# Plain row writes for the first scatter into each sum, and PE's filling products in another order ahead of the router

## The chip, the cores and the metric

The kernel runs on one core of a Trainium2 chip. The metric is the device time of one execution in microseconds; the number before is the median of 3 executions. A profile of one further execution shows what each engine did. PE is the engine for matrix products, DVE, ACT and POOL are the vector, scalar and GpSimd engines, and SP issues most DMAs.

## The reference

The input x has 2 sequences of 1024 tokens with 128 features. A Mamba block (a scan over 1024 steps with 16 states) and a small MLP come first; what the change touches is the second half, a mixture of 8 experts in which each expert picks its tokens:

```
x  = x + layernorm(mamba_and_mlp(layernorm(x)))
xf = layernorm(x).reshape(2048, 128)
route_prob = softmax(xf @ Ws + bs).T              # 8 x 2048
route_vals, routes = top_k(route_prob, 256)       # 256 tokens for each expert
xin = xf[routes]                                  # 8 x 256 x 128
h   = gelu(xin @ W1 + b1)                         # 8 x 256 x 512
out = (h @ W2 + b2) * route_vals[..., None]
final = zeros(2048, 128).at[routes].add(out)      # a token may be in several experts
x  = x + layernorm(final)
```

Within one expert no token occurs twice; between experts tokens repeat.

## The kernel before

The program is written engine by engine, each with its own list of instructions, and semaphores order them. An engine works strictly through its list, so a wait holds all that stands behind it.

Tokens lie in 16 tiles of 128 rows, in four chunks c of four tiles. After the scan and the MLP, every chunk gets a layer norm whose result `xb[:, c]` is the experts' input. ACT makes it for chunks 0 and 1 (`third_norm`, L863), DVE for chunks 2 and 3 (`third_normed`, L1166). PE turns a chunk with four transposes (`turn_ffn_in(c)`, L1527), ACT copies the turned chunk out of PSUM (`take_ffn_in(c)`, L869), and PE multiplies it with the router's weights (`logits(c)`, L1533, 8 recorded products for a chunk). DVE adds the bias (L1174), and when all four chunks are there it takes the maximum, the softmax follows, and then ten rounds of counting find each expert's 256th largest probability (L1201 to L1230, with PE's counts at L1572). `warm_up(n)` (L1354) issues n products of 512 columns that nobody reads. Their one effect is that PE is busy.

The counting yields the list of tokens `idx` (L1293). From there POOL issues indirect DMAs, two for each expert, with 128 rows in each: `gather(e)` (L637) fetches an expert's token rows from `ffn_in_rows` in DRAM, 136 floats a row, and `scatter(e)` (L646) adds the expert's 256 result rows, 128 floats each, into one of two sums in DRAM, `ffn_sum_rows0` for even experts and `ffn_sum_rows1` for odd ones. Both sums were filled with zeros near the start (L539). POOL's order is gather 0 to 5, scatter 0, gather 6, scatter 1, gather 7, scatter 2 to 7. A scatter waits until its expert's result is ready (`s_expert_out`) and until the scatter before it into the same sum has landed (`s_scattered`).

For each expert PE turns the gathered rows (L1604), makes the first product (L1612), ACT makes the gelu (L919), PE the second product (L1621), and DVE adds b2 (L1306) and scales by the probability (L1310). The DVE step also waits for the landing of the scatter two experts back, because it writes the same buffer `ost[e % 2]`. In the end SP loads both sums (L492), DVE adds them and forms statistics, and the last layer norm is made and stored.

Of the kernel before, what the change touches and what calls it, by code (L numbers as in the profile page):

```python
# [5 lines left out]
ALU = mybir.AluOpType  # L6
# [18 lines left out]
def sandwich_kernel(nc, x, in_w_t, conv_w, conv_b, xp_w_t, dt_w_t, dt_b, a_log, d_skip, out_w_t,  # L25
# [4 lines left out]
    TAPS = conv_w.shape[1]  # L30
    R = dt_w_t.shape[0]
    E, _, F = w1.shape
    P = 128
    N = B * T
# [37 lines left out]
    SUMS = 2  # L72
    fin_dram = [nc.dram_tensor(f"ffn_sum_rows{i}", (N, DM), F32, kind="Internal").ap() for i in range(SUMS)]

    with ExitStack() as ctx:
# [3 lines left out]
        def sem(name):  # L79
            return ctx.enter_context(nc.semaphore(name))  # L80
# [70 lines left out]
        def lent(ring, at, *dims):  # L151
            n = 1
            for d in dims:
                n *= d
            names = " ".join(f"d{i}" for i in range(len(dims)))
            kw = {f"d{i}": d for i, d in enumerate(dims)}
            v = ring[:, at:at + n]
            return v.rearrange(f"p ({names}) -> p {names}", **kw) if len(dims) > 1 else v
# [61 lines left out]
        ost = [lent(DBf, XI + 2 * FK * KSEL + i * SH * DM, SH, DM) for i in range(2)]  # L220
# [17 lines left out]
        def x2_bank(c):  # L238

            return (1, 3, 0, 2)[c]  # L240
# [83 lines left out]
        s_scattered = [sem(f"scattered{i}") for i in range(SUMS)]  # L324
# [176 lines left out]
        def _(pool):  # L501
# [139 lines left out]
            def scatter(e):  # L641
                pool.wait_ge(s_expert_out, 2 + e + 1)

                pool.wait_ge(s_scattered[e % SUMS], CLEARED + (e // SUMS) * 32)
                for j in range(SH):
                    pool.indirect_dma_start(  # L646
                        out=fin_dram[e % SUMS][:, :], out_offset=bass.IndirectOffsetOnAxis(ap=idx[:, e, j:j + 1], axis=0),
                        in_=ost[e % 2][:, j, :], in_offset=None, compute_op=ALU.add).then_inc(s_scattered[e % SUMS], 16)

            pool.wait_ge(s_ffn_in_stored, 16 * NC)  # L650
            for i in range(SUMS):
# [3 lines left out]
            for e in range(E - 2):  # L655
                gather(e)
            scatter(0)
            gather(E - 2)
            scatter(1)
            gather(E - 1)  # L660
            for e in range(2, E):
                scatter(e)
# [687 lines left out]
        def _(pe):  # L1350
            def warm_up(n, to=7):

                for _ in range(n):
                    pe.matmul(PS[:, to, :], ones_b[:, :], ones_b[:, :].unsqueeze(1).broadcast_to([P, CH // P, P]),  # L1354
                              start=True, stop=True)
# [168 lines left out]
            def turn_ffn_in(c):  # L1524
                pe.wait_ge(*((s_ffn_in, c + 1) if c < HC else (s_ffn_in_on_vector, c - HC + 1)))
                for j in range(CT):
                    last = pe.transpose(PS[:, x2_bank(c), j * P:(j + 1) * P], xb[:, c, j, :], ident[:, :])  # L1527
                last.then_inc(s_ffn_in_turned, 1)

            def logits(c):  # L1530
                pe.wait_ge(s_ffn_in_t, c + 1)
                for j in range(CT):
                    last = pe.matmul(PS[:, NC + c, j * E:(j + 1) * E], xbT[:, c, j * P:(j + 1) * P], wsr[:, :],  # L1533
                                     start=True, stop=True)
                last.then_inc(s_logit_product, 1)
# [18 lines left out]
            turn_ffn_in(0)  # L1554
            warm_up(4)
            logits(0)
            turn_ffn_in(1)
            warm_up(4)
            logits(1)
            warm_up(8)  # L1560
            turn_ffn_in(2)
            turn_ffn_in(3)
            logits(2)
            logits(3)
# [32 lines left out]
            with pe.Fori(0, E // XP) as it:  # L1597
                e = it * XP
# [66 lines left out]
```

## Time and profile before

| what | us |
|---|---|
| median of 3 executions (412.51 to 414.33) | 412.62 |
| the profiled execution's own time | 410.05 |
| its span, first to last instruction | 408.2 |
| mean granted PE clock, as a share of full | 0.88 |

The profile gives, for the span, which engine was busy when, the chain of work that ended last, and each instruction with the wait ahead of it. Times of rows are microseconds from the start of the span; the mean of a group is in nanoseconds. Line numbers are those of the kernel printed above.

### The profile page before, as it was taken

What the parts mean: (1) busy time and instruction counts of PE and PEld (TensorE: products, weight loads), DVE (VectorE), ACT (ScalarE), POOL (GpSimd) and SP (SyncE); (2) the same over time, 40 slices, a digit from 0 to 9 for tenths busy, and PEclk for the clock granted to TensorE, in tenths of its full rate; (3) what the DMA queues carried; (4) which work ended last, traced back from release to release, by engine and by line L of the source; (5) the groups of instructions that cost most, each with busy time, mean ns of one, the idle gap of its engine ahead of it and who ended that gap; (6) DMA issues with size and microseconds to landing.
All of it is one profiled execution on the core that took longest, in us unless ns stands there. A gap on an engine that the chain in (4) does not pass through costs nothing.

```text
span 408.2 us, 3679 instructions
## 1 busy us (share of the span) xinstructions
PE 288.9 (71%) x1113; PEld 150.5 (37%) x1113; DVE 315.8 (77%) x493; ACT 176.9 (43%) x288; POOL 273.6 (67%) x161
## 2 busy tenths in 40 slices
PE   7899815869775674986955878996867757997000
PEld 3344202324231231632322333665633334977000
DVE  5979999999999999999999999458476750222145
ACT  2578894443444333364544336573340042533013
POOL 4932696999999999299999996127200007788723
PEclk9999865969899988898999889999898977999555
DMA  7389143235562656233555410000640002563553
GB/s 192 110 224 329 74 161 103 104 114 194 206 204 106 205 168 244 104 103 126 185 187 165 161 51 0 2 1 26 165 127 0 0 2 53 150 143 32 88 157 103
DMA packets 33212, 49.69 MB, mean 122 GB/s; under 512 B 5574, under 2 KB 22700, under 8 KB 33196
## 3 DMA queue, kind: packets, MB, share of 16 engines
q1 hardware_dynamic: 29772, 45.24, 34.1%
q0 software_dynamic: 3424, 4.26, 5.7%
q8 instruction: 6, 0.10, 0.1%
q14 instruction: 10, 0.08, 0.1%
HBM read 43.92 MB, written 5.57 MB: 121 GB/s over the span
## 4 chain that ended last, share of the span: by engine, by line
DVE 30%; POOL 25%; issue 20%; PE 11%; ACT 7%; POOLq 3%; DMA 2%; DVEq 1%; ACTq 0%
DVE PS L1082 9%; POOL DB L586 8%; POOL ffn_sum_rows L646 6%; POOL DB L561 5%; DVE PS L1092 4%; DVE DB L1085 4%; POOL DB L637 4%; PE PS L1354 3%; DVE DB L1090 3%; PE PS L1572 2%; DMA ffn_sum_rows<-DB,idx 1%; POOLq L554 1%; DVE PS L1039 1%; POOL rs L596 1%; POOL rs L555 1%
## 5 line engine op out<-in xcount | busy, mean ns | idle before, releaser
L1468 PE MATMUL PS<-DB,ident 128*128 128x512 f32 x256 | 128.2, 655 | 53.3 <-POOL DB L561 39.9
L586 POOL TENSOR_TENSOR DB<-DU,BC 128x2048 f32<-128x2048 f32 x31 | 140.1, 4536 | 6.8 <-PE PS L1468 6.0
L1468 PEld LDWEIGHTS PS<-DB,ident 128*128 128x128 f32 x256 | 51.3, 208 | 128.5 <-issue 69.3
L1082 DVE TENSOR_TENSOR_SCAN PS<-PS,DB 128x1024 f32<-128x1024 f32 x32 | 73.0, 2281 | 0.4 <-POOL DB L586 0.3
L742 ACT ACTIVATE PS<-DT,aneg 128x1024 f32<-128x1024 f32 x32 | 35.8, 1118 | 67.5 <-DVE DB L1085 64.9
L751 ACT ACTIVATE PS<-DT,aneg 128x1024 f32<-128x1024 f32 x32 | 35.7, 1117 | 45.4 <-DVE DB L1094 26.0
L561 POOL TENSOR_TENSOR DB<-DB,BC 128x1024 f32<-128x1024 f32 x19 | 45.1, 2374 | 5.8 <-DVE DB L1090 5.8
L637 POOL DMA_INDIRECT DB<-ffn_in_rows,idx x16 | 15.5, 969 | 42.6 <-DVE idx L1293 38.0
L1090 DVE TENSOR_TENSOR_SCAN DB<-PS,DB 128x1024 f32<-128x1024 f32 x19 | 43.3, 2279 | 0.0
L1085 DVE TENSOR_TENSOR DB<-PS,BC 128x1024 f32<-128x1024 f32 x32 | 39.2, 1225 | 1.1
L1354 PE MATMUL PS<-ones_b 128*128 128x512 bf16 x120 | 34.6, 431 | 1.8 <-POOLq L511 1.8
L1092 DVE TENSOR_TENSOR_SCAN PS<-PS,DB 128x1024 f32<-128x1024 f32 x13 | 29.7, 2287 | 0.0
L646 POOL DMA_INDIRECT ffn_sum_rows<-DB,idx x16 | 25.1, 1569 | 4.9 <-issue 4.3
L1306 DVE TENSOR_TENSOR DB<-PS,b2r 128x256 f32<-128x256 f32 x8 | 3.4, 425 | 23.4 <-DMA ffn_sum_rows<-DB,idx 17.6
L1612 PE MATMUL PS<-DB,DA 128*128 128x256 f32 x64 | 17.2, 416 | 1.8 <-ACT DB L912 1.8
L1354 PEld LDWEIGHTS PS<-ones_b 128*128 128x128 bf16 x120 | 12.3, 111 | 15.6 <-issue 6.9
L547 POOL TENSOR_TENSOR DU<-DT,XC 128x1024 f32<-128x1024 f32 x3 | 7.0, 2347 | 16.4 <-DVE DT L1041 16.4
L1621 PE MATMUL PS<-DA,DB 128*128 128x128 f32 x128 | 15.6, 276 | 1.2 <-DVE DB L1310 1.2
L940 ACT ACTIVATE DB<-DB,nb,rs 128x128 f32<-128x128 f32 x12 | 4.9, 483 | 26.4 <-DVE nb L1325 26.4
L1094 DVE TENSOR_TENSOR DB<-PS,BC 128x1024 f32<-128x1024 f32 x13 | 15.9, 1224 | 0.5
L1621 PEld LDWEIGHTS PS<-DA,DB 128*128 128x128 f32 x128 | 15.1, 192 | 1.5 <-issue 1.4
L906 ACT ACTIVATE BC<-BC 128x128 bf16<-128x128 bf16 x16 | 3.4, 295 | 26.6 <-DVE BC L1273 26.6
(214 smaller groups left out, 448.3 us busy)
## 6 DMA issues: line engine op xcount, KB each, us to landing
BC<-bc_rows SPq DMA_DIRECT2D x64, 512.0 KB, 4.6
DA<-in_L_ffn_W_dram SPq DMA_DIRECT2D x16, 256.0 KB, 4.1
DB<-ffn_sum_rows SPq DMA_DIRECT2D x8, 256.0 KB, 4.3
ffn_sum_rows<-zero POOLq DMA_DIRECT2D x4, 384.0 KB, 4.7
X<-in_L_attn_x_dram SPq DMA_DIRECT2D x4, 256.0 KB, 3.5
ffn_in_rows<-DB SPq DMA_DIRECT2D x4, 256.0 KB, 3.1
out_dram<-DB SPq DMA_DIRECT2D x4, 256.0 KB, 2.5
XA<-in_L_attn_conv_w_dram SPq DMA_DIRECT2D x1, 512.0 KB, 4.6
```

What stands on the lines that cost most here:

```text
L561: pool.tensor_tensor(DB[:, i, 1, :], DB[:, i, 1, :], BC[:, i, 1, :], ALU.mult).then_inc(s_states_times_c_on_pool, 1)
L586: pool.tensor_tensor(DB[:, i, :, :], DU[:, b, :, :], BC[:, i, 0, :].unsqueeze(1).broadcast_to([P, H, T]), ALU.mult).then_inc(s_input_term, 1)
L637: pool.indirect_dma_start(out=xi[e % XP][:, j, :], out_offset=None, in_=xb_dram[:, :], in_offset=bass.IndirectOffsetOnAxis(ap=idx[:, e, j: ...
L646: pool.indirect_dma_start(out=fin_dram[e % SUMS][:, :], out_offset=bass.IndirectOffsetOnAxis(ap=idx[:, e, j:j + 1], axis=0), in_=ost[e % 2 ...
L742: act.activation(states[0], DT[:, b, 0, :], ACT.Exp, scale=aneg[:, 0, s:s + 1]).then_inc(s_decay_first_half, 1)
L751: act.activation(states[1], DT[:, b, 1, :], ACT.Exp, scale=aneg[:, 1, s:s + 1]).then_inc(s_decay_second_half, 1)
L1082: dve.tensor_tensor_scan(states[0], states[0], DB[:, i, 0, :], 0.0, ALU.mult, ALU.add).then_inc(s_states_first_half, 1)
L1085: dve.tensor_tensor(DB[:, i, 0, :], states[0], BC[:, i, 1, :], ALU.mult).then_inc(s_states_times_c_first_half, 1)
L1090: dve.tensor_tensor_scan(DB[:, i, 1, :], states[1], DB[:, i, 1, :], 0.0, ALU.mult, ALU.add).then_inc(s_states, 1)
L1092: dve.tensor_tensor_scan(states[1], states[1], DB[:, i, 1, :], 0.0, ALU.mult, ALU.add).then_inc(s_states, 1)
L1354: pe.matmul(PS[:, to, :], ones_b[:, :], ones_b[:, :].unsqueeze(1).broadcast_to([P, CH // P, P]), start=True, stop=True)
L1468: last = pe.matmul(PS[:, 2 * hc + h, :], ident[:, :], DB[:, i, h, hc * CH:(hc + 1) * CH], start=(k % NS == 0), stop=False, skip_group_chec ...
```

## The change

Two edits that don't touch each other. In the first, the scatters of experts 0 and 1, each the first into its sum, write their rows with `ALU.bypass` in place of `ALU.add`. The sums are still filled with zeros beforehand, and every wait stays. In the second, PE's list ahead of the counting rounds is put in another order. There were 16 filling products between the first turn and the third (4 ahead of `logits(0)`, 4 ahead of `logits(1)`, 8 after it). Now the 4 ahead of `logits(0)` stay, 14 stand between `logits(0)` and `turn_ffn_in(1)`, none stand behind that, and `turn_ffn_in(2)` comes ahead of `logits(1)`. The 14 products that follow `logits(3)` stay.

```diff
                     pool.indirect_dma_start(
                         out=fin_dram[e % SUMS][:, :], out_offset=bass.IndirectOffsetOnAxis(ap=idx[:, e, j:j + 1], axis=0),
-                        in_=ost[e % 2][:, j, :], in_offset=None, compute_op=ALU.add).then_inc(s_scattered[e % SUMS], 16)
+                        in_=ost[e % 2][:, j, :], in_offset=None,
+                        compute_op=ALU.add if e >= SUMS else ALU.bypass).then_inc(s_scattered[e % SUMS], 16)
...
             turn_ffn_in(0)
             warm_up(4)
             logits(0)
+            warm_up(14)
             turn_ffn_in(1)
-            warm_up(4)
+            turn_ffn_in(2)
             logits(1)
-            warm_up(8)
-            turn_ffn_in(2)
             turn_ffn_in(3)
             logits(2)
             logits(3)
```

## Rows read from the trace of the kernel before

**Rows 1.** The page: span, and the chain that ended last, by engine.

```profile
span 408.2 us, 3679 instructions
DVE 30%; POOL 25%; issue 20%; PE 11%; ACT 7%; POOLq 3%; DMA 2%; DVEq 1%; ACTq 0%
```

**Rows 2.** The chain that ended last, around the router: start, duration, engine, tile, line.

```profile
284.92 1.66 ACT DB L863 x4
286.61 1.12 PE PS L1527 x4
287.73 1.71 PE PS L1354 x4
289.44 1.07 PE PS L1533 x8
290.51 1.74 PE PS L1354 x8
...
292.73 0.59 ACT DB L869
293.37 1.97 PE PS L1533 x16
295.35 0.21 DVE LG L1174
```

**Rows 3.** Timeline of the same stretch: start, duration, engine, line, operation, count, [idle before].

```profile
279.99 0.60 PE L1527 MATMUL PS<-ident,DB 128*128 128x128 f32 x4
...
281.29 1.04 PE L1533 MATMUL PS<-wsr,DB 128*128 128x8 f32 x8
...
287.14 1.12 DVE L1166 TENSOR_SCALAR DB<-XA,mv,rs 128x128 f32<-128x128 f32 x4
...
289.06 1.12 DVE L1166 TENSOR_SCALAR DB<-XA,mv,rs 128x128 f32<-128x128 f32 x4 [0.80 <-POOL rs L620]
...
295.17 3.18 PE L1354 MATMUL PS<-ones_b 128*128 128x512 bf16 x14
...
299.71 0.69 PE L1572 MATMUL PS<-BC,ones_b 128*128 128x56 bf16 x16 [1.36 <-DVE BC L1219]
```

**Rows 4.** PE by stretch: mean busy and total busy, (instructions), granted clock, DMA share, GB/s.

```profile
283.10:286.50 3.40, 0.00 (x0) 1.00 0.00 0
286.50:289.90 3.40, 3.29 (x12) 0.50 0.51 141
289.90:293.30 3.40, 3.23 (x21) 1.00 0.61 147
```

**Rows 5.** The chain that ended last, POOL's indirect DMAs.

```profile
336.26 1.13 POOL DB L637
...
351.45 1.64 POOL ffn_sum_rows L646
...
379.20 1.45 POOL ffn_sum_rows L646
...
384.77 5.30 DMA ffn_sum_rows<-DB,idx
```

**Rows 6.** Lines L646 and L637 and tile ffn_sum_rows: minimum/median/maximum ns; landing in us.

```profile
L646 POOL DMA_INDIRECT ffn_sum_rows<-DB,idx x16: 1553/1553/1637, 351.4 to 384.8; - x16
DMA to landing us min/median/max: 3.2/3.3/5.3
L637 POOL DMA_INDIRECT DB<-ffn_in_rows,idx x16: 940/944/1126, 336.3 to 363.0; - x16
L539 POOL DMA_DIRECT2D ffn_sum_rows<-zero x6: 772/850/1107, 18.4 to 22.8; - x6
```

**Rows 7.** Timeline of the experts: PE's first products, DVE's last step of a result.

```profile
341.20 3.61 PE L1612 MATMUL PS<-DB,DA 128*128 128x256 f32 x8 [0.46 <-ACT DB L912]
...
345.49 1.99 PE L1612 MATMUL PS<-DB,DA 128*128 128x256 f32 x8 [0.46 <-ACT DB L912]
...
350.25 0.48 DVE L1310 TENSOR_SCALAR DB<-DB,prob 128x128 f32<-128x128 f32 x2
...
377.63 0.80 DVE L1310 TENSOR_SCALAR DB<-DB,prob 128x128 f32<-128x128 f32 x2
```

## The prediction, made before the changed kernel was run

> **What bounds the kernel now.** I read the chain of work that ended last first, because both edits are short and only count where they lie on it. DVE and POOL carry over half of it [rows 1]. The change touches it at two places, which lie on one chain one behind the other, so what they bring adds up.
>
> The first place is the router [rows 2]. ACT finishes the normed chunk 1 at 286.57, PE turns it, and then PE works without a pause through fillers (1.71 us), logits of chunk 1, fillers again (1.74 us) and the turns of chunks 2 and 3. Its last product ends at 295.34, DVE adds the bias at 295.35, and softmax and the ten counting rounds hang on that. What the reader is to see: the chunks that PE turns so late had long been there. DVE had chunk 2 ready at 287.14 + 1.12 = 288.26 and chunk 3 at 289.06 + 1.12 = 290.18 [rows 3], and PE came to them behind eight fillers, at about 292. Ahead of chunk 1, on the other hand, PE does nothing for 4 us: logits 0 end at 281.29 + 1.04 = 282.33 and the next turn starts at 286.61. Not one PE instruction is in the stretch 283.1 to 286.5, and right behind it the granted clock is 0.50, which is 1.2 of 2.4 GHz, and then 1.00 again [rows 4].
>
> The second place is POOL's list of indirect DMAs, from 336.26 until 384.77 + 1.55 = 386.3 [rows 5, 6]. The chain runs on POOL all that time: 12 gathers in the 15.19 us from 336.26 to 351.45, 1.27 us each, so about 0.3 us between two, and then scatters and gathers with no other engine in between. A scatter takes 1.553 us on POOL and a gather 0.944 us, although both name 128 rows [rows 6].
>
> **The change part by part.** *The turns.* In the new order PE has its 14 fillers while it would wait for chunk 1 anyway. Fourteen took 3.18 us at full clock [rows 3], so they run from 282.33 to 285.5, and chunk 1 comes at 286.57: they are hidden, with 1.1 us to spare. Without cover they would cost what they take beyond 4.24 us. Since PE is now busy in most of the stretch that was empty, I take the full clock for what follows. Then: turn 1 from 286.61, 0.60 us as turn 0 took at full clock [rows 3], to 287.2. Turn 2 starts when DVE delivers, 288.3 to 288.9. That is the wait which the change puts ahead of logits 1; behind it are queued logits 1 and turn 3, and nobody needs either of them sooner, since DVE adds the biases only after it has made chunk 3. Logits 1 take 0.98 us (sixteen took 1.97 [rows 2]), to 289.9. Turn 3 waits for chunk 3 and runs from 290.2 to 290.8. Logits 2, whose ACT copy was made by 289.5, run to 291.8; ACT's copy of chunk 3 takes 0.59 us [rows 2] and is made by 291.5; logits 3 end at 292.8 at the latest, or 292.6 if they follow as closely as before. DVE then adds at about 292.7 instead of 295.35. **Gain 2.65 us.** What is late next is DVE's chunk 3 at 290.18, which nothing here moves.
>
> What hangs on that: the 14 fillers behind logits 3 move with it. They ended 1.36 us before the first counts [rows 3], and both start earlier by the same amount, so they stay hidden. Softmax, the counts and the token list come 2.65 us sooner. The weights of the experts and the stores on SP's queue are issued by their own times, and the gathers, 40 us later, don't meet them.
>
> *The scatters.* Four of POOL's 16 scatter DMAs (experts 0 and 1, two each) write plainly. The trace has no indirect plain write. Its nearest rows are the adding scatter, 1.553 us, and the gather, 0.944 us: the same engine, 128 indexed rows, rows of 512 and of 544 bytes, no addition. So the price of one lies between 0.944 and 1.553, and the gain of four between 4 x 0.609 = 2.44 us and nothing. Which end depends on whether the addition makes the scatter dear or the direction does. The zero fills are plain writes into the same DRAM tensors, with more rows in each, and take 0.850 us [rows 6]. Writing to DRAM by itself is thus not dear, and I take the gather's price: **gain 2.4 us.** A value below the gather's isn't excluded (the rows are shorter, 512 to 544 bytes), 4 x 0.944 x 32 / 544 = 0.2 us more; one above 1.553 would need a plain write to give POOL more work than an addition, and I keep 0.3 us for it.
>
> Nothing else takes the gain away, as far as the rows go. Scatter 0 can't start before expert 0's result, at 350.25 + 0.48 = 350.73, and starts at 351.45 [rows 5, 7]; that order is kept. Later the tightest case is expert 6: its result is there at 378.43, its scatter starts at 379.20 [rows 5, 7], 0.8 us of slack in a loop of DVE waiting for the scatter two experts back to land (3.3 us [rows 6]). Scatters 2 to 7 keep their price, so that loop moves forward as one. Its entry is the new part: at 1.27 us for each of scatter 0, gather 6, scatter 1, gather 7 (eight DMAs), scatter 2 comes at 351.45 + 10.1 = 361.6. The second DMA of scatter 0 starts at 352.7 and lands by 356.0, that of scatter 1 starts at 357.8 and lands by 361.1, so expert 2's result can be there by 357 and expert 3's by 362.4, ahead of scatter 2 (361.6) and scatter 3 (365.3). The landing of a plain write may be shorter than that of an addition, as the add has to read its target first; that only adds slack.
>
> The Trainium skill (DMA: Bandwidth & Descriptors, section "SWDGE vs HWDGE vs iDMA") says that POOL's software writes one pair of descriptors for one DMA operation, a read and a write, and names the accumulation only as a feature of that path; by it an addition wouldn't be dearer to issue than a copy, and the 0.609 us would come from the direction. No row here can tell; the zero fills speak against it. That is the first rival.
>
> *The sum.* 2.65 + 2.4 = 5.05 us. The profiled execution takes 410.05 us, of which 408.2 are span [rows 1]; after it would take 405.0. The median of the runs lies 2.6 us above the profiled execution, which I carry over unchanged: 412.6 - 5.05 = 407.6.
>
> **The rivals.** *First, the scatter's price is that of the direction.* Four plain writes take 1.55 us each. Only the turns pay: 412.6 - 2.65 = 410.0. For it speaks only that no plain indexed write is in the trace; against it the zero fills.
>
> *Second, the clock falls for part of the turns.* PE has gaps of about 1 us between the turns, and the clock was seen to fall only after the empty stretch [rows 4]. If it is at half from 286.5 to 289.9 as before, turn 1 takes 1.12 us [rows 2], turn 2 runs to 289.4, logits 1 to 290.8, turn 3 to 291.4, and logits 2 and 3 to 293.4: the gain of the turns is 1.9, the whole 412.6 - 1.9 - 2.4 = 408.3. If it is at half until the counts, turn 3 ends at 291.3, the logits, at twice 0.98 us each, at 295.3, so nothing is gained, and the 14 fillers at 1.71 / 4 = 0.43 us each [rows 2] end at 301.3, 1.6 us after the counts were due [rows 3]: 412.6 + 1.6 - 2.4 = 411.8. Against the longer form speaks that after 3.3 us of work at half clock the clock was full again [rows 4].
>
> *Third, slower: the fillers in the gap stand in front of the turn.* This is one mechanism at one place, the 14 fillers ahead of turn 1. They have 286.57 - 282.33 = 4.24 us, 0.30 us each; above that they push turn 1. At half clock they take 6.0 us and turn 1 starts at 288.3. All that follows at half clock: turns 1 and 2 to 290.5, logits 1 to 292.5, turn 3 to 293.6, logits 2 and 3 to 297.5, 2.2 us later than now, and the 14 fillers behind them end 1.6 us after the counts are due: 3.8 us lost, 1.4 net of the scatters, 414.0, and 416.4 if the scatters bring nothing. Against it: the clock is 1.00 for the whole of the stretch before 286.5 [rows 4], and fillers keep it busy. In an execution that isn't profiled the drops may fall elsewhere, so I don't set it to zero.
>
> *Beside these:* the clock's drops come at other places in the later stages. A drop made expert 0's first product take 3.61 us where the next took 1.99 [rows 7], 1.6 us, of which 0.7 us would be hidden by POOL's lead over DVE (350.73 against 351.45). One drop more or less there moves the time by up to 0.9 us either way at most.
>
> **How the numbers follow.** Both parts pay in full, 407.6: 56%. Scatters bring nothing, turns pay, 410.0: 18%. Clock at half in part of the turns, scatters pay, 408.3: 10%; the same without the scatters, 410.7: 4%. Clock at half until the counts, 411.8: 8%. The slower rival, 414.0 and more: 4%. The likeliest is the first. What can be told from no change is 0.5%, 2.06 us, so faster means below 410.6. The first and the third case are faster whole; 410.0 is faster in 14 of its 18, since it lies only 0.6 us inside; sum 80%. Same: the other 4 of those, the 4, and 7 of the 8: 15%. Slower: the last 4 and the 1 left: 5%. The range goes from 407.6 less the 0.2 for shorter rows, 0.9 for a clock drop that goes away and 0.6, a third of what lies between the three runs before (405.9) up to 410.0 with its own 0.9 and 0.3 (411.2). It leaves out the 8 and the 4 above.
>
> **What the changed profile would show.** Right: 14 fillers between 282.3 and 285.5, turn 1 in 0.6 us, turn 2 at 288.3 and turn 3 at 290.2 each right behind DVE's chunk, the last bias add near 292.7; four scatters of about 0.95 us beside twelve of 1.55; scatter 2 starting 5 us earlier, and POOL still without a wait until its last scatter. Wrong: scatters of experts 0 and 1 at 1.55 us; a granted clock of 0.50 between 286 and 296; fillers that end after 286.6; a scatter that waits for DVE or for a landing. A median that is off although all this holds would mean that the 2.6 us between the profiled execution and the median is not a constant.

## The result, and the profile after

The changed kernel has a median of 408.03 us (4 runs, 407.83 to 408.76) beside 413.03 us for the kernel before (412.51 to 414.33): a ratio of 0.988 with a 95% interval of 0.985 to 0.992, 5.0 us less. The forecast was 407.6. The size is right. The two terms behind it have to be looked at one by one, because the two profiled executions lie only 1.3 us apart (410.05 and 408.76), and the profile doesn't show what I said it would at the router.

POOL's part first: line L646 of the page by line, then the chain that ended last (start, duration).

```profile
span 407.0 us, 3683 instructions
```

```profile
L646 POOL DMA_INDIRECT ffn_sum_rows<-DB,idx x16: 979/1553/1627, 352.5 to 383.3; - x16
```

```profile
337.33 1.13 POOL DB L637
...
352.51 1.00 POOL ffn_sum_rows L646
...
358.96 0.99 POOL ffn_sum_rows L646
...
362.80 1.63 POOL ffn_sum_rows L646
...
383.33 5.34 DMA ffn_sum_rows<-DB,idx
```

The minimum of the scatters is now 979 ns where it was 1553 [rows 6]. The four plain ones take 1.00, 0.98, 1.00 and 0.99 us. From the first gather to the first scatter it is 15.18 us as before (15.19 [rows 5]). From the start of the first scatter to the end of the last it was 384.77 + 1.55 - 351.45 = 34.87 us, and is 383.33 + 1.55 - 352.51 = 32.37: 2.50 us gone.

Then the router. Timeline of the profile after (start, duration, engine, line; PE L1355 are fillers, L1528 turns, L1534 logits, DVE L1175 the bias add):

```profile
284.16 3.18 PE L1355 MATMUL PS<-ones_b 128*128 128x512 bf16 x14
286.89 1.65 ACT L864 ACTIVATE DB<-XA,nb,rs 128x128 f32<-128x128 f32 x4 [3.69 <-POOL nb L605]
288.59 0.66 PE L1528 MATMUL PS<-ident,DB 128*128 128x128 f32 x4 [1.24 <-ACT DB L864]
290.24 0.88 PE L1528 MATMUL PS<-ident,DB 128*128 128x128 f32 x4 [1.00 <-DVE DB L1167]
290.91 1.72 PE L1534 MATMUL PS<-wsr,DB 128*128 128x8 f32 x8
292.48 1.09 PE L1528 MATMUL PS<-ident,DB 128*128 128x128 f32 x4
293.37 3.42 PE L1534 MATMUL PS<-wsr,DB 128*128 128x8 f32 x16
296.64 5.21 PE L1355 MATMUL PS<-ones_b 128*128 128x512 bf16 x14
296.83 0.21 DVE L1175 TENSOR_TENSOR LG<-PS,bsr 128x32 f32<-128x32 f32 x1 [1.49 <-PE PS L1534]
```

PE by stretch (mean and total busy, instructions, granted clock, DMA share, GB/s):

```profile
284.00:287.30 3.30, 3.30 (x17) 1.00 0.02 5
287.30:290.50 3.20, 0.96 (x7) 1.00 0.29 82
290.50:300.80 10.30, 10.30 (x42) 0.50 0.81 236
```

The order is as planned: 14 fillers in the gap, 1.24 us of waiting behind them, turn 1 in 0.66 us where it took 1.12 [rows 2], turn 2 right behind DVE. But from 290.5 on, the granted clock is 0.50, 1.2 of 2.4 GHz. Before it fell, PE had 0.96 us of work in 3.2 us; and it stays down for 10.3 us in which PE is busy without a pause. So logits 1 take 1.72 us instead of 0.98, logits 2 and 3 take 3.42 instead of 1.97 [rows 2], and the 14 fillers 5.21 instead of 3.18 [rows 3].

All starts before the router are 2.0 us later in this execution than in the profile before, in code that isn't changed. The first load of x landed late (on the page X takes 4.8 us to land, 3.5 before), which makes 1.35 of it at ACT's first copy, and the rest gathers in the scan. So I count the router from the end of ACT's chunk 1, 288.54 here and 286.57 before [rows 2]: the last bias add starts after 8.29 us, it was 8.78, and the first threshold of the counts (DVE L1226) after 13.76, it was 13.86. Up to there the two profiles show next to nothing from the turns.

One more piece comes after the counts, in code that neither edit touches. PE has two groups of 16 products there (L1589), with waits between. The second group ran at half clock in the profile before and at full clock in this one; the first row is from the profile before:

```profile
331.51 1.86 PE L1589 MATMUL PS<-BC 128*128 128x128 bf16 x16 [1.78 <-ACT BC L906]
```

```profile
333.38 1.05 PE L1589 MATMUL PS<-BC 128*128 128x128 bf16 x16 [1.78 <-ACT BC L907]
```

That is 0.8 us on the chain, so the first scatter starts 352.51 - 288.54 = 63.97 us after chunk 1, where it was 351.45 - 286.57 = 64.88. Counted to there, these two profiles differ by 0.9 us.

### The profile page after: what moved, and what is told of

Its sections match the earlier page's. It is cut to its first block, busy times and chain, and to the rows that moved or that the text cites. A ratio compares the mean times of both kernels' runs of the same rounds, so it can differ in the third digit from the quotient of the medians.

```text
span 407.0 us, 3683 instructions
## 1 busy us (share of the span) xinstructions
PE 294.7 (72%) x1115; PEld 153.0 (38%) x1115; DVE 315.9 (78%) x493; ACT 176.9 (43%) x288; POOL 271.2 (67%) x161
## 4 chain that ended last, share of the span: by engine, by line
DVE 34%; PE 20%; POOL 19%; issue 14%; ACT 6%; DMA 4%; DVEq 1%; POOLq 0%; SPq 0%; ACTq 0%
DVE PS L1083 10%; POOL DB L586 6%; POOL ffn_sum_rows L646 5%; DVE PS L1093 4%; POOL DB L561 4%; DVE DB L1086 4%; PE PS L1469 4%; POOL DB L637 3%; DVE DB L1091 3%; DMA ffn_sum_rows<-DB,idx 2%; PE PS L1572 2%; PE PS L1521 2%; PE PS L1355 2%; PE PS L1513 2%; DVE bst L955 2%
## 5 line engine op out<-in xcount | busy, mean ns | idle before, releaser
L1469 PE MATMUL PS<-DB,ident 128*128 128x512 f32 x256 | 132.0, 670 | 50.5 <-POOL DB L561 36.4
L1469 PEld LDWEIGHTS PS<-DB,ident 128*128 128x128 f32 x256 | 52.8, 214 | 128.5 <-issue 70.4
L637 POOL DMA_INDIRECT DB<-ffn_in_rows,idx x16 | 15.4, 964 | 42.1 <-DVE idx L1294 37.6
L1355 PE MATMUL PS<-ones_b 128*128 128x512 bf16 x122 | 37.2, 453 | 1.8 <-POOLq L511 1.8
L646 POOL DMA_INDIRECT ffn_sum_rows<-DB,idx x16 | 22.7, 1418 | 4.9 <-issue 4.6
L1355 PEld LDWEIGHTS PS<-ones_b 128*128 128x128 bf16 x122 | 13.1, 116 | 17.8 <-issue 10.2
L547 POOL TENSOR_TENSOR DU<-DT,XC 128x1024 f32<-128x1024 f32 x3 | 7.1, 2351 | 16.4 <-DVE DT L1042 16.4
```

The costliest lines, as they stand in the source:

```text
L646: pool.indirect_dma_start(out=fin_dram[e % SUMS][:, :], out_offset=bass.IndirectOffsetOnAxis(ap=idx[:, e, j:j + 1], axis=0), in_=ost[e % 2 ...
L1469: last = pe.matmul(PS[:, 2 * hc + h, :], ident[:, :], DB[:, i, h, hc * CH:(hc + 1) * CH], start=(k % NS == 0), stop=False, skip_group_chec ...
```

## The experiments

Four kernels ran first, beside the same 18 runs of the kernel before (median 412.97). Edits are shown against the kernel before where the old order or the single halves are meant, and otherwise against the changed kernel.

**The scatters alone.**

```diff
-                        in_=ost[e % 2][:, j, :], in_offset=None, compute_op=ALU.add).then_inc(s_scattered[e % SUMS], 16)
+                        in_=ost[e % 2][:, j, :], in_offset=None,
+                        compute_op=ALU.add if e >= SUMS else ALU.bypass).then_inc(s_scattered[e % SUMS], 16)
```

> Only the first edit: the scatters of experts 0 and 1 write plainly, PE's order is that of before. The theory (the addition makes the scatter dear, POOL's list bounds the experts' stage): four scatters of about 0.98 us as in the changed kernel's profile, 4 x (1.553 - 0.985) = 2.3 us less time, a ratio of 0.9945 to the kernel before, and the rest as before. Rival (POOL's new slack is eaten by a landing or by DVE): under 1 us. If this run alone gave 4 us or more, the turns would be worth little and the 5.0 us of the pair of medians would come from the scatters.

Measured: 410.72 us (12 runs, 407.5 to 412.62), ratio 0.9943 (0.9918 to 0.9969), 2.25 us less, as expected. The stretch from the first scatter to the end of the last is 32.37 us as in the changed kernel. The surprise is in its router, whose code is that of before. Timeline, and PE in a stretch of it:

```profile
286.88 1.12 PE L1528 MATMUL PS<-ident,DB 128*128 128x128 f32 x4 [4.28 <-ACT DB L864]
287.79 1.91 PE L1355 MATMUL PS<-ones_b 128*128 128x512 bf16 x4
289.50 1.72 PE L1534 MATMUL PS<-wsr,DB 128*128 128x8 f32 x8
291.07 3.57 PE L1355 MATMUL PS<-ones_b 128*128 128x512 bf16 x8
294.44 1.86 PE L1528 MATMUL PS<-ident,DB 128*128 128x128 f32 x8
...
298.16 0.21 DVE L1175 TENSOR_TENSOR LG<-PS,bsr 128x32 f32<-128x32 f32 x1 [0.68 <-PE PS L1534]
```

```profile
286.90:293.00 6.10, 6.10 (x21) 0.50 0.57 151
293.00:295.00 2.00, 2.00 (x7) 0.50 1.05 355
```

The same list that took 8.78 us in the profile before takes 298.16 - 286.84 = 11.32 us here, because the clock stays at half until about 296 and not until 289.9 [rows 4]: eight fillers in 3.57 us where they had 1.89 us. The first threshold comes after 16.42 us instead of 13.86. Two of the 12 runs (407.5 and 407.84) are 2.4 to 2.8 us shorter than this profiled one, so this length of the router needn't be that of every run.

**The turns alone.**

```diff
             logits(0)
+            warm_up(14)
             turn_ffn_in(1)
-            warm_up(4)
+            turn_ffn_in(2)
             logits(1)
-            warm_up(8)
-            turn_ffn_in(2)
             turn_ffn_in(3)
```

> Only the second edit: PE's fillers and turns in the new order, all scatters add. My forecast was 2.65 us less (ratio 0.9936). The profile of the changed kernel speaks for a rival: the granted clock fell at 290.5, behind the turns, and stayed at half until 300.8, so that the last bias add came 0.5 us sooner than before counted from the normed chunk 1, and the 14 fillers then delayed the counts by about 1.5 us. If that is what most executions do, this run gains 0 to 1 us (ratio 0.998 to 1.000); if the profiled execution was the exception, 2 to 2.7 us.

Measured: 410.15 us (7 runs), ratio 0.9937 (0.9914 to 0.9959), 2.8 us less. The rival's size (0 to 1 us) is refuted although its description is right: in this profile too the clock is at half from 291.9 to 298.8, and logits 2 and 3 take 3.42 us. What was probably wrong in it is the side it compared with, the short profiled execution of the kernel before. The two halves together make 0.9943 x 0.9937 = 0.9880, the ratio of the changed kernel: the terms add.

**Both, once more.** No edit.

> The changed kernel once more beside the two halves. It should give the sum of the two: 2.3 plus whatever the turns give. By the forecast 5.0 us (0.988); if the turns give nothing, 2.3 to 3 us (0.994). Its profile is a second look at where the granted clock falls; if that depends on chance, it falls elsewhere than at 290.5 this time.

Measured: 408.07 us (5 runs, 407.73 to 408.59), ratio 0.9882 (0.9860 to 0.9904). The clock is at half from 290.0 to 300.3, the bias add starts 8.28 us after chunk 1 and the first threshold 13.77 after it, within 0.01 us of the first profile. In three profiles of the new order the clock fell each time.

**Fillers between the turns as well.**

```diff
             turn_ffn_in(1)
+            warm_up(4)
             turn_ffn_in(2)
             logits(1)
+            warm_up(4)
             turn_ffn_in(3)
```

> The changed kernel with 4 fillers more behind the turn of chunk 1 and 4 behind the logits of chunk 1, where PE waits for DVE anyway (about 1.1 and 0.3 us). Theory that the products with 8 columns and the turns don't hold the clock and fillers do: the clock stays at full through the logits and the counts start on time, 0.5 us lost to fillers that don't fit, 1 to 3 us faster than the changed kernel where that one loses the clock. Rival that the clock falls there whatever PE does, or that the order is all: same time as the changed kernel or up to 0.6 us slower.

Measured: 406.36 us (5 runs, 405.69 to 408.38), ratio 0.9851 (0.9825 to 0.9878), 1.7 us less than the changed kernel beside it. Timeline, and the clock of 20 us:

```profile
287.54 1.03 PE L1355 MATMUL PS<-ones_b 128*128 128x512 bf16 x4
...
289.19 0.96 PE L1534 MATMUL PS<-wsr,DB 128*128 128x8 f32 x8
290.01 1.02 PE L1355 MATMUL PS<-ones_b 128*128 128x512 bf16 x4
...
290.87 0.60 PE L1528 MATMUL PS<-ident,DB 128*128 128x128 f32 x4
291.30 1.90 PE L1534 MATMUL PS<-wsr,DB 128*128 128x8 f32 x16
...
293.24 0.21 DVE L1175 TENSOR_TENSOR LG<-PS,bsr 128x32 f32<-128x32 f32 x1 [0.73 <-PE PS L1534]
```

```profile
284.00:304.00 20.00, 15.30 (x138) 1.00 0.55 148
```

This is the timeline that I had forecast for the change. The bias add starts 293.24 - 286.99 = 6.25 us after chunk 1 (forecast 292.7 - 286.57 = 6.1), and the clock is full throughout. The first threshold comes after 11.34 us, 2.4 sooner than in the changed kernel. Of these, 1.7 appear in the median. The time around the span is 1.8 to 3.8 us in these five runs, where it is 1.8 to 1.9 in nearly all others, but that doesn't account for the rest: the spans alone have medians of 404.3 here and 406.1 in the changed kernel beside it, 1.8 us apart. A piece of the profile's gain is lost at the first scatter. It now waits for expert 0's result (0.77 us of idle POOL, ended by DVE), because the whole of PE's first product for that expert (L1614 here) is at half clock: 3.78 us, where it took 3.25 in the changed kernel's profile.

Four more ran on another chip, where the kernel before has a median of 414.06 us (21 runs), so ratios are compared.

**No fillers in the gap.**

```diff
             logits(0)
-            warm_up(14)
             turn_ffn_in(1)
```

> The changed kernel without the 14 fillers ahead of the turn of chunk 1, the order kept. It asks what the fillers in the gap do apart from the order. Theory (the gap lets the clock fall, so turns and logits run at half): turns 1.1 us each, logits 1.7 us for 8, the last bias add at the time of the changed kernel or up to 0.5 us later, the fillers behind it at half clock, so 0 to 1.5 us slower than the changed kernel (408.1). Rival, from the two profiles of the changed kernel, where the clock fell at about 290 in spite of the gap fillers: they bring nothing, same time within 0.5 us.

Measured: 409.28 us (10 runs), ratio 0.990 (0.987 to 0.993), against 0.988 of the changed kernel: the intervals overlap. The profile shows the difference at its place. PE by stretch:

```profile
283.00:286.70 3.70, 0.00 (x0) 1.00 0.00 0
286.70:300.40 13.70, 13.06 (x49) 0.50 0.81 216
```

The clock is at half from where PE takes up work again, and the first threshold comes 14.6 us after chunk 1, 0.9 later than with the gap's fillers. In the new order these earn about 1 us by the profiles and 0.8 by the ratios, whose intervals leave room for more or for nothing. In the profiles they put off the fall and don't prevent it.

**The old order, with the gap filled.**

```diff
             logits(0)
+            warm_up(14)
             turn_ffn_in(1)
             warm_up(4)
             logits(1)
             warm_up(8)
             turn_ffn_in(2)
```

> The kernel before (all scatters add, old order, 16 fillers between the turns) plus 14 fillers ahead of the turn of chunk 1. Theory (what costs is the clock; the fillers hold it): from the normed chunk 1 the last bias add comes after 0.6 + 0.9 + 1.0 + 1.8 + 1.1 + 2.0 = 7.4 us at full clock, where the profile of before has 8.8 and that of the scatter-only kernel 11.3; so 1.4 to 3.9 us less than the kernel before, 409 to 411.5, as much as the whole new order gives (410.15). Rival (the order is what pays, PE is late because fillers stand ahead of turn 2): 0.5 us at most, 412.5.

Measured: 409.71 us (12 runs), ratio 0.9914 (0.9885 to 0.9943), beside 0.9937 of the turns alone. As far as the intervals tell, this is all the gain of the turns without turning anything sooner, and its rival (0.5 us at most) is refuted. The clock stays at 1.00 from 284 to 304, and the bias add starts 7.28 us after chunk 1, 7.4 being expected:

```profile
284.00:304.00 20.00, 15.86 (x130) 1.00 0.54 148
```

**The kernel before, a second profile.** No edit.

> The kernel before, unchanged, for a second profile of it. Its first profile took 410.05 us where its runs have a median of 413.0; counted from the end of the normed chunk 1 its first threshold came after 13.9 us, in the scatter-only kernel with the same PE order after 16.4. If the first profile was a lucky place of the clock's drop, this one shows about 16.4 and a time near 413; if not, 13.9 again.

Measured: 410.25 us, the bias add 8.80 and the first threshold 13.88 us after chunk 1, the clock at half from 286.8 to 290.2 only. The second profile is of the same kind as the first, so "16.4 in this one too" was wrong. But both profiled executions are among the shortest: the 21 runs beside it go from 409.63 to 415.58. The long form of the clock's fall was seen in the scatter-only kernel, whose profiled execution (410.27) is near its median (410.72). So the longer form as the usual one of the old order rests on that profile and on the sum below, not on a profile of the kernel before.

Two things bear on it. Each run has a mean granted clock. Of the 50 runs of the kernel before that stand beside the experiments, the five under 411 us all have 0.884 or 0.885, and the 33 from 413 us up have 0.855 to 0.881 (median 0.867); the two profiled ones have 0.880 and 0.884. So its usual runs do spend more time at half clock than its shortest ones, though the mean doesn't say in which stage. But the start differs too: chunk 1 is ready at 286.57 and 286.84 in the two profiles of the kernel before, and at 286.6 to 288.5, in the middle at 287.9, in all 14 profiles of this document, whose code up to there is the same. So 1.0 to 1.3 us of what lies between the two profiled executions and the median can come from ahead of the router.

**As many fillers as in the changed kernel.**

```diff
-            warm_up(14)
+            warm_up(10)
             turn_ffn_in(1)
+            warm_up(4)
             turn_ffn_in(2)
             logits(1)
+            warm_up(4)
             turn_ffn_in(3)
...
-            warm_up(14, 3)
+            warm_up(10, 3)
```

> As the kernel with fillers between, but with the 8 added fillers taken from the two groups of 14, which become 10 and 10, so that PE has as many instructions as in the changed kernel. The kernel with 8 more had a span of 402.4 in 405.69 us, 3.3 us around the span, where all others have 1.8 to 2.5. If the added instructions cost that, this one is back at 1.8 and takes 402.5 + 1.8 = 404.3 us when the clock holds. Rival: the time around the span is no matter of their number: 406.4 as before; and if 10 fillers in the gap are too few, the clock falls and it is 408.

Measured: 405.98 us (6 runs, 405.24 to 407.18), ratio 0.983 (0.979 to 0.988). The bias add again starts 6.28 us after chunk 1. The time around the span is 1.8 to 2.6 us and the whole isn't the 404.3 of the theory, so the number of instructions doesn't settle it.

The last four, beside 11 runs of the kernel before (414.26):

**Four fillers, behind turn 1 only.**

```diff
             turn_ffn_in(1)
+            warm_up(4)
             turn_ffn_in(2)
```

> The changed kernel with 4 fillers more, all behind the turn of chunk 1, none behind the logits of chunk 1. It asks how much filling the clock needs there. If these 4 alone hold it, the last bias add comes 6.4 us after the normed chunk 1 as in the kernel with 8 more, and the ratio to before is near 0.984; if not, 8.3 us and 0.988 as in the changed kernel.

Measured: 407.3 us (406.19 to 408.84), ratio 0.985 (0.981 to 0.989). In its profile the last bias add starts at 294.79, 6.48 us after chunk 1. The clock is at half from 293.8 to 297.2, so it falls 1 us ahead of that add, within logits 2 and 3 (2.29 us instead of 1.90). Four bring nearly the whole gain in this execution. Whether they do in each isn't shown: the runs reach up to 408.84, and only one was profiled.

**24 and 34 fillers in the gap.**

```diff
             logits(0)
-            warm_up(14)
+            warm_up(24)
             turn_ffn_in(1)
```

> The changed kernel with 24 fillers ahead of the turn of chunk 1 in place of 14. At full clock they take 5.4 us where 4.24 are free, so the turn of chunk 1 starts about 1.2 us late. Theory that this is hidden, since turn 2 waits for DVE until 1.7 us after the normed chunk 1 and turn 3 until 3.6 us after it: the last bias add not later than in the changed kernel (8.5 us after the normed chunk 1), and 2 us sooner if the longer filling also holds the clock. My rival of the prediction (fillers that outlast the gap push the turns and all behind them) gives 1.2 us more than the changed kernel.

Measured: 406.36 us (405.52 to 409.15), ratio 0.983 (0.979 to 0.987). Timeline:

```profile
283.50 5.34 PE L1355 MATMUL PS<-ones_b 128*128 128x512 bf16 x24
...
288.68 0.60 PE L1528 MATMUL PS<-ident,DB 128*128 128x128 f32 x4
289.63 0.66 PE L1528 MATMUL PS<-ident,DB 128*128 128x128 f32 x4 [0.35 <-DVE DB L1167]
...
293.98 0.21 DVE L1175 TENSOR_TENSOR LG<-PS,bsr 128x32 f32<-128x32 f32 x1 [0.73 <-PE PS L1534]
```

Turn 1 starts 0.8 us after chunk 1 is there, and it costs nothing: turn 2 still waits for DVE, and the bias add starts 293.98 - 287.89 = 6.09 us after chunk 1.

> The same with 34 fillers, 7.6 us in a gap of 4.24: the turn of chunk 1 starts 3.4 us late at full clock. DVE's chunk 3 is ready 3.6 us after the normed chunk 1, and turn 1, turn 2 and logits 1 take 2.2 us ahead of turn 3, so here 2.0 us should come out at the last bias add at full clock (8.1 us after the normed chunk 1 where the kernel with fillers between has 6.4). Ratio to before 0.988 to 0.993. If the pushed turns cost their full 3.4 us it is 9.5 us or more.

Measured, with 34 in place of 24: 407.34 us (4 runs), ratio 0.984 (0.979 to 0.989), a little under the 0.988 to 0.993 expected, and the bias add 7.55 us after chunk 1 where 8.1 were expected. That is 1.5 us later than with 24, where 10 fillers take 2.2 us, so the place from which fillers cost lies between 24 and 34.

**All scatters plain.**

```diff
-                        compute_op=ALU.add if e >= SUMS else ALU.bypass).then_inc(s_scattered[e % SUMS], 16)
+                        compute_op=ALU.bypass).then_inc(s_scattered[e % SUMS], 16)
```

> The changed kernel with all 16 scatters writing plainly, so the sum over experts is left out (a later expert's row replaces an earlier one's). It measures the price of the addition over the whole list and what is late next. If POOL's list stayed the bound, 12 more scatters at 0.57 us less give 6.8 us less than the changed kernel (401.2). The loop over two experts then takes 5.1 us on POOL for four scatters, against one landing (3.3 us), DVE's 1.1 us and the two issues for each buffer, 5.7 us in all, and PE's products, so I expect POOL to wait and 4 to 6 us less, 402 to 404.

This kernel leaves out the sum over experts: where a token is in several, the later row replaces the earlier one. It serves for the price alone. Measured: 404.47 us (6 runs), ratio 0.980 (0.975 to 0.985), some 3.5 us less than the changed kernel by the ratios, a little under the 4 to 6 expected. Line L646 by line, and the chain behind it:

```profile
L646 POOL DMA_INDIRECT ffn_sum_rows<-DB,idx x16: 968/972/1002, 350.3 to 377.3; - x16
```

```profile
366.22 0.56 POOL ffn_sum_rows L646
...
367.49 2.25 DMA ffn_sum_rows<-DB,idx
...
371.13 2.23 DMA ffn_sum_rows<-DB,idx
```

All 16 take 0.97 to 1.00 us, later experts and their lighter DMA traffic included. So the addition makes a scatter dear, and not the direction. The stretch from the first scatter to the end of the last falls by 4.4 us only, to 28.0, where 12 x 0.58 = 7.0 us of issue are gone. The rest is in POOL's idle time ahead of three scatters, 1.39 and 1.36 us ended by a landing and 0.74 ended by DVE, where 0.3 is usual.

What the profiles say of the router, counted from the end of chunk 1 on ACT (my subtraction of two rows each):

| kernel | bias add | first threshold | first scatter | clock at half around the router |
|---|---|---|---|---|
| before (two profiles) | 8.8, 8.8 | 13.9, 13.9 | 64.9, 64.9 | 286.5 to 289.9; 286.8 to 290.2 |
| scatters alone (old order) | 11.3 | 16.4 | 67.4 | 286 to 296 |
| old order, gap filled | 7.3 | 12.4 | 63.3 | not from 284 to 304 |
| changed (two profiles) | 8.3, 8.3 | 13.8, 13.8 | 64.0, 64.0 | 290.5 to 300.8; 290.0 to 300.3 |
| changed, all scatters plain | 7.8 | 12.9 | 62.6 | 291.6 to 298.4 |
| turns alone | 8.1 | 13.2 | 63.4 | 291.9 to 298.8 |
| new order, gap empty | 8.6 | 14.6 | 65.1 | 286.7 to 300.4 |
| fillers between as well | 6.25 | 11.3 | 61.4 | not from 284 to 304 |
| the same with 10 and 10 | 6.3 | 11.4 | 61.9 | not until the counts |
| four behind turn 1 | 6.5 | 11.6 | 61.7 | 293.8 to 297.2 |
| 24 in the gap | 6.1 | 11.2 | 61.7 | not from 284 to 304 |
| 34 in the gap | 7.55 | 12.6 | 63.6 | not from 284 to 304 |

From the first threshold to the first scatter the profiles differ by up to 1.3 us (49.7 to 51.0). The second group of L1589 takes 1.86 us in seven of the 14 and 1.05 in the others. In four kernels (turns alone, fillers between with 14 and with 10, four behind turn 1) the first scatter also comes behind 0.8 to 1.0 us of idle POOL, waiting for expert 0's result.

## Why the prediction was right, and where it wasn't

**The two terms add.** Right: both lie on one chain, and the separate ratios multiply to that of the whole.

**The scatter's price.** Right in its reason, as the run with all scatters plain shows, and nearly in size. I took the gather's 0.944; it is 0.98 to 1.00. The gain on POOL's list is 2.50 us (forecast 2.4) and 2.25 in the medians. It isn't below the forecast though the plain price is higher, because the four adds that were replaced took 1.56 to 1.64 us and not the median 1.553: they sum to 1.64 + 1.56 + 1.62 + 1.58 = 6.40 us against 3.97 for the plain ones. The first rival (the direction is dear) is refuted by the run with all scatters plain. The Trainium skill (DMA: Bandwidth & Descriptors, "SWDGE vs HWDGE vs iDMA") gives one pair of descriptors for an operation and no price for an accumulation. No run here counts descriptors; what fails is my inference from it that an addition is no dearer to issue: 1.55 against 0.98 us for the same 128 rows says otherwise. The slack that I listed held; POOL waits for nothing but about 0.3 us between DMAs until its last scatter.

**The turns.** The size came out (2.8 us measured, 2.65 forecast), but not by the steps given; that the two numbers agree is luck. The step that failed is "since PE is now busy in most of the stretch that was empty, I take the full clock for what follows". The clock held through the gap and fell behind the turns, where PE has waits of 1.24 and 1.00 us and nothing but turns between them. From 290.5 my second rival, "at half until the counts", came true: turn 3 in 1.09 us, 3.42 us for logits 2 and 3, and fillers that delay the counts, though by 0.4 us only (5.47 from the bias add to the first threshold, 5.08 before) and not by 1.6. I had priced it at 411.8 us and given it 8%. Its sum was also wrong in itself. It let turn 3 end at 291.3 with logits 1 left out; at half clock these run from 289.4 to 291.4, turn 3 to 292.5 and logits 2 and 3 to 296.4, 1.1 us more than I had.

It didn't cost that, in part because the clock fell 2 us later, counted from chunk 1, than the rival had it, and, as it seems, because a second step failed on the other side. I carried the 2.6 us between the profiled execution before and the median over unchanged, as if they had no cause. The likely cause is the same clock at the same place: in the scatter-only kernel, with the same order on PE, the first threshold comes 16.42 - 13.86 = 2.56 us later than in my profile. Counted to the first scatter, the changed kernel's 64.0 is 3.5 us less than those 67.4 and 0.9 less than the 64.9 of the profiles before, and the 2.6 to 2.8 us of the medians lie between the two. So runs of the kernel before that mostly have the long form would give what was measured. An early start of its two profiled executions, by 1.0 to 1.3 us, is the rival for part of it, and no run separates the two. What is shown: I computed the gain from a short execution before to an ideal one after (8.8 to 6.1 us at the bias add), and the changed kernel takes 8.3, 2.2 us more. What makes up for this lies partly in L1589 (0.8 us) and for the rest in what lies between the profiled execution before and its median. I had held that constant.

What the turns really bring is then probably mostly the clock. Filling the gap in the old order gives as much (0.9914, 0.9885 to 0.9943) as the new order with the filled gap (0.9937, 0.9914 to 0.9959), and the first scatter starts 63.3 and 63.4 us after chunk 1. The new order takes PE's own time off the path, but it also takes away the 12 fillers that had held the clock between the turns.

**The slower rival.** It didn't occur: the fillers ended 1.24 us ahead of chunk 1, by the forecast 1.1. Its threshold was wrong. I let every filler beyond 4.24 us push the whole chain; the run with 24 pushes turn 1 by 0.8 us, and that is hidden behind DVE's chunk 2 and chunk 3, which bound the turns next.

**What stays open.** No profile of the kernel before itself shows the long form of the clock's fall, so how the 2.6 us divide between the clock at the router, the start and later stages isn't shown. Nor does any run say why the second group of L1589 keeps the full clock in both profiles of the changed kernel. Why the time around the span grew to 3.8 us in some runs with more fillers isn't known; it has both values for one kernel. And the best of the variants (24 in the gap, 0.983; fillers between, 0.983 and 0.985) can't be told apart. They are faster than the kernel before; of these, the one with fillers between also ran beside the changed kernel and is 1.7 us faster, with runs that overlap (405.69 to 408.38 against 407.73 to 408.59).

## What to carry to other kernels

Where PE waits for other engines in small pieces, look at the granted clock of the stretch before reordering. Here 14 fillers in the largest gap alone let the clock fall in the waits behind it; four in each of these waits held it, and so did 24 in the gap. A filler in front of a wait costs nothing until it outlasts what is late next. Before a difference is worked out from one profiled execution, place that execution among the runs: if it is 2 to 3 us under the median, look for the stretch that makes them differ, for the change may act on just that, and compare the stages up to the end of the chain and not only the one that was edited. An indirect scatter that doesn't have to add is cheaper for the issuing engine by more than a third, which counts where POOL's list is the path.

## What the runs showed of the hardware

An indirect scatter of 128 rows of 512 bytes takes POOL 1.55 us with an addition and 0.97 to 1.00 us without; the gather of 128 rows of 544 bytes takes 0.944 us.

PE busy without a pause doesn't by itself bring the clock back: it stayed at half for 10.3 us of unbroken work in the changed kernel, and in the kernel with the empty gap for 13.7 us, the last 12 of them unbroken. The work was turns, products with 8 columns and, for the last part, fillers; the clock came back while these ran. With 4 fillers of 512 columns in each of the two waits it didn't fall between 284 and 304.

The clock's fall moves between profiles of one order of PE: at half for 3.4 us (286.5 to 289.9) in the kernel before, and for 10 us (286 to 296) with only the scatters changed.
